# The chunked recurrence of a delta-rule attention layer: hinted loops, a pair table moved, absolute sums spread

**Profile.** The page is one execution under the profiler, slowest core; times in us unless marked ns, Lnnn a source line. Parts: engine busy times, 40 slices in busy tenths (PEclk is TensorE's granted clock), DMA queues, the critical chain, the costliest instruction groups (busy, mean ns, idle before and its releaser), DMA issues. The chain is left out here.

```text
span 2905.7 us, 56260 instructions
## 1 busy us (share of the span) xinstructions
PE 2606.8 (90%) x17797; PEld 2235.6 (77%) x17906; DVE 2037.9 (70%) x5887; ACT 1201.0 (41%) x2393; POOL 1443.1 (50%) x1215
## 2 busy tenths in 40 slices
PE   8999999999996799898988989897737997899999
PEld 6888888888885688888887888887626776788887
DVE  4776876886785488888888888888438885533333
ACT  4454455445443233232323233232437774533333
POOL 2635535534635688887878788888112320000000
PEclk9999999999998899999999999999559999999999
DMA  5465566466466655555555555555354552300000
GB/s 127 129 185 171 144 165 175 137 170 184 137 172 182 215 201 218 204 224 203 198 190 191 190 190 196 196 196 177 138 195 181 190 208 76 148 11 11 11 11 15
DMA packets 417357, 454.80 MB, mean 157 GB/s; under 512 B 122496, under 2 KB 367232, under 8 KB 393856
## 3 DMA queue, kind: packets, MB, share of 16 engines
q1 hardware_dynamic: 417152, 452.22, 46.8%
HBM read 321.49 MB, written 131.14 MB: 156 GB/s over the span
## 5 line engine op out<-in xcount | busy, mean ns | idle before, releaser
L355 PE MATMUL pa_ps<-pa_x_hi,pa_w_hi 128*128 128x512 f32 x1296 | 507.2, 391 | 8.7 <-ACT pa_y L298 4.5
L355 PE MATMUL pa_ps<-pa_x_hi,pa_w_lo 128*128 128x512 f32 x1296 | 505.0, 390 | 0.0
L355 PE MATMUL pa_ps<-pa_x_lo,pa_w_hi 128*128 128x512 f32 x1296 | 504.9, 390 | 0.0
L438 DVE SCALAR_TENSOR_TENSOR pa_cv<-pa_y,pa_taps,pa_cv 128x2048 f32<-128x2048 f32 x144 | 357.1, 2480 | 17.8
L1169 DVE TENSOR_TENSOR pb_tmp<-pb_gb,pb_ps 128x112 f32<-128x112 f32 (+6 forms) x1792 | 329.1, 222 | 42.8 <-POOL pb_gb L767 35.5
L1174 DVE TENSOR_TENSOR pb_ps<-pb_ps,pb_tmp 128x112 f32<-128x112 f32 (+6 forms) x1792 | 332.7, 227 | 6.2 <-DVE pb_ps L1174 2.6
L767 POOL TENSOR_TENSOR pb_gb<-pb_gb,pb_ng 128x448 f32<-128x448 f32 (+6 forms) x448 | 331.5, 783 | 4.0 <-DMA pb_gb<-scratch_pairs 4.0
L355 PEld LDWEIGHTS pa_ps<-pa_x_hi,pa_w_hi 128*128 128x128 f32 x1296 | 243.6, 188 | 66.5 <-ACT pa_y L298 9.1
L751 POOL TENSOR_TENSOR pb_UT<-pb_UT,pb_crow 128x1024 f32<-128x1024 f32 x120 | 281.7, 2365 | 5.9 <-DMA pb_crow<-scratch_crow 5.9
L355 PEld LDWEIGHTS pa_ps<-pa_x_hi,pa_w_lo 128*128 128x128 f32 x1296 | 243.7, 188 | 50.9
L355 PEld LDWEIGHTS pa_ps<-pa_x_lo,pa_w_hi 128*128 128x128 f32 x1296 | 243.7, 188 | 50.0
(11 more groups left out here) (193 smaller groups left out, 5461.3 us busy)
## 6 DMA issues: line engine op xcount, KB each, us to landing
pb_crow<-scratch_crow SPq DMA_DIRECT2D x30, 2048.0 KB, 9.4
pb_gb<-scratch_pairs SPq DMA_DIRECT2D x64, 896.0 KB, 6.7
pa_o_ng<-scratch_beta SPq DMA_DIRECT2D x16, 1024.0 KB, 8.0
scratch_ng<-pa_o_ng SPq DMA_DIRECT2D x16, 1024.0 KB, 4.5
scratch_A<-pa_o_A SPq DMA_DIRECT2D x16, 1024.0 KB, 4.5
scratch_vt<-pa_o_vt SPq DMA_DIRECT2D x16, 1024.0 KB, 4.5
scratch_q<-pa_o_q SPq DMA_DIRECT2D x16, 1024.0 KB, 6.9
scratch_g<-pa_o_g SPq DMA_DIRECT2D x16, 1024.0 KB, 7.7
```

What stands on the lines that cost most here:

```text
L355: last = nc.tensor.matmul(out, w[:, mat, k, :], xx[:, k, b * S:(b + 1) * S], start=(k == 0 and n == 0), stop=(k == KT - 1 and n == 2))
L438: nc.vector.scalar_tensor_tensor(out=out, in0=yy[:, :, k:k + S], scalar=tap(k), in1=out, op0=ALU.mult, op1=ALU.add).then_inc(s_tap, 1)
```

**Timings so far.**

| what | value |
|---|---|
| measured time, median of 3 runs | 2910.91 us (2899.97 to 2916.32) |
| time of the profiled execution | 2907.41 us |
| its span | 2905.7 us |
| PE busy | 2606.8 us, 90% of the span |
| VectorE (DVE) busy | 2037.9 us, 70% |
| GpSimd (POOL) busy | 1443.1 us, 50% |
| ScalarE (ACT) busy | 1201.0 us, 41% |
| mean granted clock | 0.951 |

**Reference program.**

```python
B, S, HID, NH, DV = 4, 512, 512, 16, 128
def step(St, inp):                       # 512 steps, for each of 4 x 16 heads
    q_t, k_t, v_t, a_t, b_t = inp
    err = einsum('bhvk,bhk->bhv', St, k_t) - v_t
    St = a_t[..., None] * St - (b_t[..., None] * err)[..., None] * k_t[:, :, None, :]
    return St, einsum('bhvk,bhk->bhv', St, q_t)
# q, k, v: silu(causal conv over 4 steps of x @ W); a, beta: sigmoid(x @ W + b)
o = layernorm(o) * sigmoid(x @ Wg);  x = layernorm(x + o @ Wo)
scale = mean(abs(W)) + 1e-8;  Wq = clip(round(W / scale), -1, 1) * scale   # W_up, W_gate, W_down
x = layernorm(x + (silu(x @ up) * (x @ gate)) @ down)
```

**Patch.** The loops of the recurrence are built with a hint on the back edge. The compute engines' loops run six times instead of seven, and the last two of those cycles are written out (kinds `MIDDLE` and `LATE`). GpSimd makes the table of block 1 of the next cycle at the end of a cycle, next to that of block 0, and not at the start of its own cycle. The weights' first four pieces are issued in the cycle `LATE`; the 48 sums are spread by `SUMS` over the end of cycle `LATE` (8), the last cycle (36) and the time after it (4), where each of eight places in the last cycle had 6. In the last cycle the filler ahead of a transpose of X is four products and not two.

```diff
--- before.py
+++ after.py
@@ -559,16 +559,17 @@
         T_FIRST = [[24, 27], [28, 31]]
         T_GRAM = [4, 7, 8, 11]
         T_KT = [18, 19, 22, 23]
-        T_PAST = [{4: 3}, {}, {3: 2, 6: 3, 10: 2, 17: 3, 21: 4, 26: 3, 30: 7}]
+        T_PAST = [{4: 3}, {}, {}, {3: 2, 6: 3, 10: 2, 17: 3, 21: 4, 26: 3, 30: 7}]
 
 
         D_START, D_CH = 6, 32
         D_CROSS = [[0, 9, 15, 30], [16, 25, 31, 14]]
         D_STATE = [17, 21, 1, 5]
         D_S = [26, 27, 28, 29, 10, 11, 12, 13]
-        D_PAST = [{0: 9, 13: 2}, {}, {16: 9, 25: 5, 31: 15}]
-
-        FIRST, MIDDLE, LAST = range(3)
+        D_PAST = [{0: 9, 13: 2}, {}, {}, {16: 9, 25: 5, 31: 15}]
+
+        FIRST, MIDDLE, LATE, LAST = range(4)
+        SUMS = [0, 0, 0, 0, 0, 0, 0, 4, 8, 11, 16, 21, 25, 29, 34, 39, 44]
         FILL = [2, 2, 2, 2, 2, 2, 2, 2]
 
         all_decays = Gm[:, :, :, :, :].rearrange("p g a i t -> p (g a i t)").rearrange("p (c x) -> p c x", c=NCH)
@@ -621,11 +622,9 @@
             def load_gb(c, n):
                 sp.dma_start(flat(gb[n][:, :, :]), scr["pairs"][c, n, :, :].rearrange("h k -> (h k)").partition_broadcast(P)).then_inc(s_gb[n], 16)
 
-            def feed_forward_weights():
-
-                sp.wait_ge(s_tp, T_START + T_CH * (NCH - 2) + T_KT[3] + 1)
-                sp.wait_ge(s_us, 8 * (NCH - 1))
-                for k in range(PIECES):
+            def feed_forward_weights(first, end):
+
+                for k in range(first, end):
                     if k >= 4:
                         sp.wait_ge(s_fa, 4 * (k - 3))
                     sp.dma_start(ff_stage[k % 4].rearrange("p (n d) -> p n d", n=4),
@@ -636,17 +635,18 @@
                 sp.wait_ge(s_de, at + D_CROSS[1][3] + 1 + 4)
                 sp.dma_start(flat(scr["o"][c, :, :, :]), flat(O[p][:, :, :])).then_inc(s_os[p], 16)
 
-            def cycle(c, p, kind, more2):
+            def cycle(c, p, kind):
                 at, at_d = T_START + T_CH * c, D_START + D_CH * c
                 if kind != FIRST:
                     sp.wait_ge(s_x[1], solved(c - 1, 3))
                     load_gb(c, 3)
-                if kind == MIDDLE:
+                if kind != FIRST and kind != LAST:
                     sp.wait_ge(s_tp, at + T_X[1][3] + 1)
                     load_rr(c + 1, 1 - p)
                 if kind == LAST:
-                    feed_forward_weights()
+                    feed_forward_weights(4, 8)
                     store_o(c - 1, 1 - p, at_d)
+                    feed_forward_weights(8, PIECES)
                     return
                 for j in range(4):
                     write_gram(c + 1, at + T_GRAM[j], j)
@@ -668,10 +668,15 @@
                 load(ng[:, :, :], "ng", c + 1, s_ngl)
                 sp.wait_ge(s_x[1], solved(c, 1))
                 load_gb(c + 1, 1)
-                if more2:
-                    sp.wait_ge(s_tp, at + T_KT[3] + 1)
+                sp.wait_ge(s_tp, at + T_KT[3] + 1)
+                if kind == LATE:
+                    feed_forward_weights(0, 2)
+                else:
                     load_kq(c + 2, p)
-                    sp.wait_ge(s_us, 8 * (c + 1))
+                sp.wait_ge(s_us, 8 * (c + 1))
+                if kind == LATE:
+                    feed_forward_weights(2, 4)
+                else:
                     load_crow(c + 1, 0)
                 sp.wait_ge(s_x[1], solved(c, 2))
                 load_gb(c + 1, 2)
@@ -693,13 +698,13 @@
             load_rr(1, 1)
             sp.wait_ge(s_cr, 32)
             load_crow(0, 0)
-            cycle(0, 0, FIRST, True)
-            with sp.Fori(0, NCH // 2 - 2) as i:
+            cycle(0, 0, FIRST)
+            with nc.Fori(0, NCH // 2 - 2, engines=bass.OrderedEngineSet([sp.engine]), hint_back_edge=True) as i:
                 for p in range(2):
-                    cycle(i * 2 + 1 + p, 1 - p, MIDDLE, True)
-            cycle(NCH - 3, 1, MIDDLE, True)
-            cycle(NCH - 2, 0, MIDDLE, False)
-            cycle(NCH - 1, 1, LAST, False)
+                    cycle(i * 2 + 1 + p, 1 - p, MIDDLE)
+            cycle(NCH - 3, 1, MIDDLE)
+            cycle(NCH - 2, 0, LATE)
+            cycle(NCH - 1, 1, LAST)
             store_o(NCH - 1, 1, D_START + D_CH * NCH)
             for p in range(2):
                 sp.wait_ge(s_os[p], 8 * NCH + 16 * p)
@@ -707,9 +712,11 @@
         def over_cycles(eng, cycle):
 
             cycle(0, 0, 0, 0, FIRST)
-            with eng.Fori(0, NCH // 2 - 1) as i:
+            with nc.Fori(0, NCH // 2 - 2, engines=bass.OrderedEngineSet([eng.engine]), hint_back_edge=True) as i:
                 cycle(i * 2 + 1, i, i + 1, 1, MIDDLE)
                 cycle(i * 2 + 2, i + 1, i + 1, 0, MIDDLE)
+            cycle(NCH - 3, NCH // 2 - 2, NCH // 2 - 1, 1, MIDDLE)
+            cycle(NCH - 2, NCH // 2 - 1, NCH // 2 - 1, 0, LATE)
             cycle(NCH - 1, NCH // 2 - 1, NCH // 2, 1, LAST)
 
         @block.gpsimd
@@ -779,7 +786,6 @@
                     tt(xx, xx, by, ALU.mult).then_inc(s_rs[hf], 1)
 
                 less_v(c, at_d - D_CH + D_S[3], 0)
-                with_gates(c, 1)
                 pool.wait_ge(s_rl[p], 32 * lower + 32)
                 rescale(0, 0)
                 if more:
@@ -809,6 +815,7 @@
                 if more:
                     decay(7)
                     with_gates(c + 1, 0)
+                    with_gates(c + 1, 1)
                 rescale(2, 1)
                 if more:
                     masked(at + T_FIRST[0][1], 0, 0)
@@ -818,6 +825,7 @@
             for hf in range(2):
                 masked(8 + 2 * hf + 1, 0, hf)
             with_gates(0, 0)
+            with_gates(0, 1)
             over_cycles(pool, cycle)
 
         @block.scalar
@@ -874,8 +882,9 @@
                         copy_gram(at, T_GRAM[j], j, c + 1, by=past.get(T_GRAM[j], 1))
 
                 def absolutes(part):
-                    if not more:
-                        for k in range(6 * part, 6 * part + 6):
+                    if kind >= LATE:
+                        sums = SUMS[part + (8 if kind == LAST else 0):][:2]
+                        for k in range(sums[0], sums[1]):
                             absolute(k)
 
                 copy_x(at, past, c, 0, 0)
@@ -930,6 +939,8 @@
                     copy_key(0, 8 + 2 * hf + j, 0, hf, j)
             over_cycles(act, cycle)
             copy_x(T_START + T_CH * NCH, {}, NCH - 1, 3, 1)
+            for k in range(SUMS[-1], 4 * PIECES):
+                absolute(k)
 
         @block.tensor
         def _(pe):
@@ -984,8 +995,9 @@
 
             def x_transposes(at, past, c, n, hf):
                 t = T_X[hf][n]
-                if FILL[2 * n + hf]:
-                    busy(bank_t(at, t), FILL[2 * n + hf])
+                fill = FILL[2 * n + hf] if past is not T_PAST[LAST] else 4
+                if fill:
+                    busy(bank_t(at, t), fill)
                 pe.wait_ge(s_xc[hf], NBL * c + n + 1)
                 if n:
                     pe.wait_ge(s_rs[hf], 3 * c + n)
```

**Estimate beforehand.** VectorE was taken to set the recurrence's pace. Steady part 27 us plus last cycle 32 us less 4 us for the weights made 55 us off 2910.9, so 2856 us, between 2822 and 2885 us.

**Effect.** Faster: a run takes 1.6% less time than it did.

The changed kernel takes 2861.81 us (median of four runs, 2856.55 to 2870.19); the kernel before takes 2909.76 us (four runs, 2899.97 to 2916.32). The ratio is 0.9841, with a 95% interval from 0.9803 to 0.9879, so 48 us are gone. The profiled execution took 2864.55 us, its span is 2862.8 us.

What follows compares the result with a forecast made beforehand.

Steps and rivals of the forecast that it cites:

- the steady part: Cycles of the recurrence: removing VectorE's issue gaps and pair-table waits, together at most 50 us, was counted as 27 us.
- The last cycle: Last cycle of the recurrence: 20 us from the clock and 12 us of PE's wait for ScalarE, together 32 us.
- ScalarE's stall: Last cycle: ScalarE waits for weights and sums six pieces, PE waits 11.18 us for it; 12 us counted as gone.
- the clock: Last cycle: granted clock falls to 0.50 until the stage ends; avoiding half of that excess was worth some 20 us.
- GpSimd's pair-table wait: Cycle with no jump before it: second solve waits 2.71 us for GpSimd's table, 35.5 us over the kernel.
- The gap at the loop's jump: Start of an iteration: VectorE idles 2.73 us on issue where the loop jumps back; six jumps, about 16 us.
- only gaps on VectorE or on what feeds it count: Recurrence: VectorE sets the pace, busy 53.61 of 60 us against PE's 55.70, which includes filler.
- The weights' early load: Cycle before the last: ScalarE may wait for the weights, issued late there, costing some 4 us.
- The other side: Whole kernel, 2930 us: hint useless, table delays 15 cycles by 2 us, weights stall two cycles; slower had chance 0.03.

**Why the prediction was right, and where its terms were off.**

The forecast was 2856 us in a range from 2822 to 2885 us; 2861.81 us were measured, against 2909.76 us before. The side and the size were right, in part because the steady part, put too high, and a cost that did not appear offset each other. In what follows a cycle is one chunk of 32 steps on VectorE, the 14 cycles are those between the first and the last, and their times come from one trace of each kernel. Term by term:

- **The last cycle, forecast at 32 us, gave 32.1 us, and this is the main cause.** It took 106.5 us before and 74.4 us after, from VectorE's first solve to its last; with the last cycle changed and no more (no hint on the loops, the table late), the kernel was 37.7 us faster than before. I had put 12 us to ScalarE's stall (its wait of 7.49 us for the weights and six sums, for which PE waited 11.18 us) and 20 us to the clock. By the starts of VectorE's successive solves, the three steps that hold the stall took 40.6 us before and 26.1 us after, 14.5 us less; the four steps behind them took 51.0 us before, nearly all at a granted clock of 0.50, and 33.4 us after, 21.0 us of them in steps at 1.00, 17.6 us less; the eighth took 14.88 us in both. The split is not clean, as the third of the steps ran in part at 0.50 before. The cause is the placement of the weights' loads and sums: with the sums and the loads put back as they were, and two filler products as before, the kernel took 2882.03 us where it took 2860.17 us with the sums spread, and PE's wait, now 9.72 us, and the clock of 0.50 behind it came back. Whether the earlier loads or the spread sums matter more was not run apart; of PE's 11.18 us before, 7.49 us were the loads and 3.9 us the sums. The larger filler gave nothing beside it (2860.17 us with two products, 2861.81 us with four).
- **The steady part, forecast at 27 us, gave 16.6 us over the 14 cycles; this term was too large.** By the medians it is worth even less on top of the last cycle's change: 2868.52 us without the hint and the early table, 2861.81 us with both. The step that failed is to count a part of GpSimd's pair-table wait (35.5 us over the kernel, of which 24.8 us lie in the 14 cycles) as time. The 2.71 us that I quoted for one such wait also stand in the last cycle; in the 14 cycles there are 16 of them, of about 1.6 us each. With the table late again and all else as changed the kernel took 2859.55 us, no longer than the changed one, though VectorE then waited 38.9 us for the table over the 14 cycles: its wait for PE's state products fell to 29.9 us, from 64.2 us. Two cycles in a row at a granted clock of 1.00 (a pair) took 134.9 us against 134.3 us with the early table. The last cycle took 77.0 us in that trace, but 74.5 us in the one with the table late and no hint, so nothing can be put to the table there.
- **The gap at the loop's jump** was priced at 2.73 us for each of six jumps, 16 us. Without the hint a pair took 136.3 us against 134.3 us with it, so 2.0 us per jump come off the time, some 12 us for six by this estimate. And there is a cost that I had not named: where the hinted loop ends, VectorE stands 2.92 us on issue once, which the kernel without the hint doesn't show there. The cycle that holds this took 69.5 us in the changed kernel, the one after it 66.9 us.
- **What took the rest is, at least in part, PE's queue.** In the changed loop PE is busy for 61.84 us of a cycle of 66.86 us. With three quarters of the gram products left out of that queue five of the six cycles without a long stretch at half clock took 64.0 to 65.0 us, and the wait for the state products fell from 3.9 to 2.0 us in two of them. I had said that only gaps on VectorE or on what feeds it count, and then treated GpSimd as its only feeder with no slack, though PE was busy for 55.70 us in a stretch of 60 us before the change.
- **The weights' early load, forecast to cost 4 us in the cycle before the last,** cost none: ScalarE waited 7.07 us for them, and this cycle took 66.9 us, as the full-clock cycles in the loop do. ScalarE had about as much idle time there anyway (4.22 and 3.91 us ahead of two copies in the same place before). A small cost came elsewhere: with four sums left for the time behind the last cycle the next stage begins 2.4 us later after VectorE's last solve.
- **The other side**, 2930 us, assumed that the hint brings nothing and that the early table delays the rescale by 2 us in each cycle. The table ends in time: GpSimd still waits 0.42 us for PE ahead of that rescale.

Here are two full-clock cycles of the loop in a row with the hint and the early table, by busy time of each engine (PE, PEld, VectorE, ScalarE, GpSimd, then the clock), in the kernel with two filler products in the last cycle, whose loop is the changed one:

```profile
1307.31:1374.17 66.86, 61.84 (x671) 55.87 (x670) 59.56 (x295) 20.57 (x50) 57.73 (x53) 1.00 0.55 204
1374.17:1441.60 67.43, 62.55 (x677) 56.55 (x676) 59.58 (x294) 21.20 (x51) 58.41 (x53) 1.00 0.54 207
```

PE, VectorE and GpSimd are all above 86% busy here. With three engines that close, one wait removed can expose the next, as it did with the table. What stays open is the filler's part where the wait is there: with the old placement the clock came back for 24 us of the cycle with four products and for no more than 3.4 us at a time with two, in one trace each.

**What to carry to other kernels.**

Where a side job waits for a DMA in the in-order queue of an engine that others depend on, look at what starves behind it, and at the granted clock after it: here a wait of 9.72 us and what came behind it made one cycle 27 us longer (101.8 against 75.0 us in the traces; 22 us in the medians of the kernels). Before a wait is counted as a gain, look for the next wait of the same engine within a few microseconds, and at the busy share of the one it names: 39 us of waits for GpSimd were worth about 4 us (an estimate: 0.6 us for two cycles, seven times), as PE was waited for in their place once they were gone. And a kernel like this one, whose TensorE is 92% busy in the loop, should not have its products thinned without looking at the clock.

**What was not expected of the hardware.**

- With less work for PE the kernel was slower, in the one run that was made: with 12 of 16 gram products left out it took 2957.32 us, beside 2915.82 us for the kernel before and 2861.81 us (median) for the one that it was cut from. Eight of 14 cycles had 27 to 38 us at a granted clock of 0.50; one such stretch began as PE stood idle for 2.67 us. Cycles of 64.7 us and of 82.3 us stand next to each other. The Trainium skill ("TensorE: Matmul & The Clock Gate", part 1) has the same direction in its sentence that activity releases the throttle; that PE's busy time in a full-clock cycle had only gone from 61.84 to 58.93 us is what this run adds. What brought the clock down is not shown.
- The granted clock dips to 0.50 for some 3 to 14 us at a time in the steady loop as well. Before the change four of five such dips began 2.6 to 5.1 us after a loop's jump, but two other jumps have none behind them; after it they come both in cycles behind a jump and in the others. No run here shows what brings them. Summed over the 14 cycles in steps of 2 us, half clock lasted 34.2 us before, 34.2 us after, and 6.8 us in the trace with two filler products in the last cycle, whose loop is the same; those two took 953.6 and 943.4 us for the 14 cycles. So a difference of 10 us between single traces of this kernel says nothing about a change.
- Without the hint VectorE stood idle on issue at five jumps for 16.1 us in sum, 3.9 us at the most; with it these are gone, and one wait of 2.92 us at the loop's end has come.
